# Keys of the first attention and of the self-attention split by halves of the heads

### What is the reference?

```python
x = x + _L0_xattn_ref(_layernorm(x), ctx_1024, mask, Wq, Wk, Wv, Wo)
x = x + _L0_ffn_ref(_layernorm(x), ...)
... # layers 1, 2, 3
# attention of layer 0:
q, k, v = split_heads(q_in @ Wq.T), split_heads(mem @ Wk.T), split_heads(mem @ Wv.T)
scores = einsum('bhqd,bhkd->bhqk', q, k) / sqrt(8)
attn = softmax(where(mem_mask, scores, -inf))
# self-attention inside the last expert block:
x = conv1d(x) + conv_b
q, k, v = split(x @ wqkv.T + bqkv, 3)
x = layernorm(x + softmax(q k^T / sqrt(8)) v @ wo.T + bo)
```

### What does the change do?

Instead of splitting keys by halves of the key tiles (two tiles of keys, all heads), the first attention splits by halves of the heads (all keys, heads 0 to 7 and then 8 to 15). The self-attention, which split all at once, does the same. `HK` has the heads' half as its outermost index, a matmul that makes keys yields 64 columns instead of 128, and there are twice as many of them. The turns of pairs 0 to 3 wait for the first half's low part alone, those of pairs 4 to 7 for the second's. `LEAD` and `PATIENCE` are new, and with them the order on all engines; the estimated time from issue to landing of `mask0` goes from 2.6 to 3.6 in the plan.

```diff
-PATIENCE = 0.000311
+PATIENCE = 0.00028
 LEAD = {
...
-        HK = sb("HK", [P, KT, HEADS, HALF], BF16)
+        HK = sb("HK", [P, 2, KT, HEADS // 2, HALF], BF16)
...
             def first_k_high(i):
...
-                copy(HK[:, 2 * i:2 * i + 2, :, DH * x:DH * y].rearrange("k t h (b e) -> k (t h) b e", e=DH), in_two(bank("first_keys", i), y - x))\
+                copy(HK[:, i, :, :, DH * x:DH * y].rearrange("k t h (b e) -> k (t h) b e", e=DH), in_two(bank("first_keys", i), y - x))\
...
-            def first_keys():
+            def first_keys(g):
                 pe.wait_ge(*loaded("ctx"))
                 pe.wait_ge(*done("natural", "k", 0))
-                for i in range(2):
-                    room("first_keys", i)
+                room("first_keys", g)
                 for k in range(KT):
-                    ins = pe.matmul(bank("first_keys", k // 2)[:, tile(k % 2)], CTX[:, tile(k)], query_weights(5), start=True, stop=True)
+                    ins = pe.matmul(bank("first_keys", g)[:, 64 * k:64 * (k + 1)], CTX[:, tile(k)], query_weights(5)[:, 64 * g:64 * (g + 1)], start=True, stop=True)
                 ins.then_inc(*ends("first_keys"))

             def first_key_rows(i):
                 if i == 0:
                     pe.wait_ge(*done("identity_b"))
                     pe.wait_ge(*done("first_k_mask"))
-                    pe.wait_ge(*done("first_k_low", 1))
+                pe.wait_ge(*done("first_k_low", i // 2))
                 room("first_key_rows", i)
...
-            def own_k_high():
+            def own_k_high(g):
                 x, y = K_HI
-                act.wait_ge(*done("first_key_rows", 3))
-                act.wait_ge(*done("own_keys"))
-                copy(HK[:, 0:NT, :, DH * x:DH * y].rearrange("k t h (b e) -> k (t h) b e", e=DH),
-                     bank("own_keys")[:, 0:SQ].rearrange("k (h e) -> k h e", e=DH).unsqueeze(2).to_broadcast([P, NT * HEADS, y - x, DH]))\
+                if g == 0:
+                    act.wait_ge(*done("first_key_rows", 3))
+                act.wait_ge(*done("own_keys", g))
+                copy(HK[:, g, 0:NT, :, DH * x:DH * y].rearrange("k t h (b e) -> k (t h) b e", e=DH),
+                     bank("own_keys", g)[:, 0:P].rearrange("k (h e) -> k h e", e=DH).unsqueeze(2).to_broadcast([P, HEADS, y - x, DH]))\
...
-            def own_keys():
+            def own_keys(g):
...
                 for k in range(NT):
-                    o = bank("own_keys")[:, tile(k)]
-                    pe.matmul(o, XC[:, tile(k)], query_weights(5), start=True, stop=False, skip_group_check=True)
-                    ins = pe.matmul(o, ONES[:, :], bias_rows("k", 4), start=False, stop=True, skip_group_check=True)
+                    o = bank("own_keys", g)[:, 64 * k:64 * (k + 1)]
+                    pe.matmul(o, XC[:, tile(k)], query_weights(5)[:, some], start=True, stop=False, skip_group_check=True)
+                    ins = pe.matmul(o, ONES[:, :], bias_rows("k", 4)[:, some], start=False, stop=True, skip_group_check=True)
                 ins.then_inc(*ends("own_keys"))

             def own_key_rows(i):
-                pe.wait_ge(*done("own_k_low"))
+                pe.wait_ge(*done("own_k_low", i // 2))
```

More of the change, by code:

```diff
@@ L180 @@
 LEAD = {
[L181 to L196, removed]
+        "c_kept": -76.0, ("c_kept", 0, 0): 652.0, ("c_kept", 3, 1): 652.0, ("divide", 1, 0): 1117.0, "down": -24.0, ("down", 0, 0): -313.0,
@@ new lines @@
+        ("down", 1, 0): -313.0, ("down", 1, 1): -755.0, ("down", 2, 1): -1452.0, "expert": 33.0, "exps": -156.0, ("exps", 4, 0): -337.0,
+        "first_k_copied_v": -756.0, ("first_k_copied_v", 3): -65.0, "first_k_mid": -362.0, "forward_bias": -62.0, "forward_kept": 37.0,
+        ("forward_kept", 2, 0): -1160.0, "gates_turn": 63.0, ("gates_turn", 0, 1): -1160.0, "h": -1.0, ("h", 1, 0): -122.0, "high": -232.0,
+        ("high", 0, 1): 3442.0, "inputs": 41.0, "k_high": -372.0, "k_low": -2447.0, ("k_low", 2): 332.0, "keys": -1967.0, ("keys", 1): 236.0, "load": 35.0,
@@ new lines @@
+        ("load", "ctx"): -1211.0, "low": -55.0, "maxima": -40.0, ("maxima", 1, 0): -696.0, ("maxima", 1, 1): 759.0, ("maxima", 2, 0): -317.0,
+        ("maxima", 3, 0): -490.0, "mid": -157.0, "natural": 133.0, "ones": -318.0, "own_k_mid": 1.0, "own_keys": 2.0, ("own_keys", 1): -141.0,
+        ("query_rows", 1, 1): -398.0, ("query_rows", 3, 0): -183.0, "recip": 68.0, ("recip", 0, 1): 1850.0, ("recip", 1, 0): 1850.0, ("rows", 0, 0): 6.0,
+        ("rows", 1, 1): -739.0, ("rows", 3, 1): -35.0, "scale": -508.0, ("scale", "q", 0): 322.0, ("scale", "q", 3): -129.0, "scores": -600.0,
@@ new lines @@
+        ("scores", 0, 0): -80.0, ("scores", 0, 1): 362.0, ("scores", 1, 1): 18.0, ("scores", 2, 1): -80.0, ("scores", 3, 0): -234.0, ("scores", 3, 1): 125.0,
+        "scores_t": 5.0, ("scores_t", 0, 0): 218.0, ("scores_t", 1, 1): -37.0, ("scores_t", 2, 0): -1180.0, ("shift_rows", 1, 0): -413.0,
+        ("shift_rows", 2, 0): -413.0, ("shift_rows", 3, 1): -413.0, "shifted": -12.0, ("shifted", 2, 1): 7369.0, "summed": -414.0, "sums": -83.0,
+        ("sums", 1, 0): -953.0, ("sums", 1, 1): 2.0, ("sums", 2, 0): -1737.0, ("sums", 3, 0): -953.0, "turn": -134.0, ("turn", 1, 0): 49.0,
@@ L197 @@
+        ("turn", 3, 0): -480.0, "up": -402.0, ("up", 0, 1): -94.0, ("up", 1, 0): -94.0, ("up", 2, 0): -888.0, ("up", 2, 1): -2117.0, ("up", 3, 0): 9.0,
+        "values": 4.0, ("values", 3): -3864.0, "weigh": -85.0, ("weigh", 0, 0): 77.0, ("weigh", 1, 0): 77.0, ("weigh", 1, 1): 617.0, ("weigh", 2, 0): -9.0,
 }
@@ L364, in plan @@
     last = None
-    for name, lag, kb in (("ctx", 1.6, 256.0), ("x", 1.2, 128.0), ("wq0", 1.3, 64.0), ("cols", 1.7, 50.0), ("mask0", 2.6, 1.0)):
+    for name, lag, kb in (("ctx", 1.6, 256.0), ("x", 1.2, 128.0), ("wq0", 1.3, 64.0), ("cols", 1.7, 50.0), ("mask0", 3.6, 1.0)):
         add(("load", name), us=0.47, lag=lag, kb=kb, behind=[last], rank=50.0)
@@ L404, in plan @@
     add(("natural", "k", 0), weights(0, "k"), us=0.35, rank=5.0)
-    add(("natural", "k", 4), weights(4, "k"), ("first_keys",), us=0.355, behind=[("exponentials", 0, 1)])
+    add(("natural", "k", 4), weights(4, "k"), ("first_keys", 1), us=0.355, behind=[("exponentials", 0, 1)])
     for what, a in [("q", a) for a in BIASED_Q] + [("k", 4)]:
@@ L417, in plan @@
             load("mask0") if i < 2 else ("up", 0, 0, 0) if i == NE else None, us=0.5, lag=0.7, kb=EXPERT_KB[l])
-    add(("first_keys",), load("ctx"), ("natural", "k", 0), us=0.893, takes=[("first_keys", i) for i in range(2)], behind=[("warm",)], rank=5.0)
+    for i in range(2):
+        add(("first_keys", i), load("ctx"), ("natural", "k", 0), us=0.48, takes=[("first_keys", i)], behind=[("first_keys", i - 1) if i else ("warm",)], rank=5.0)
     add(("first_k_mask",), load("mask0"), *[("minus", 0, i) for i in range(4)], us=0.23)
     for i in range(2):
-        add(("first_k_high", i), ("first_keys",), *[("minus", 0, n) for n in range(4)], us=copy(768), rank=5.0, behind=[("first_k_high", i - 1)] if i else ())
+        add(("first_k_high", i), ("first_keys", i), *[("minus", 0, n) for n in range(4)], us=copy(768), rank=5.0, behind=[("first_k_high", i - 1)] if i else ())
         add(("first_k_rest", i), ("first_k_high", i), us=vector(256), empties=("first_keys", i), rank=5.0, behind=[("first_k_rest", i - 1)] if i else ())
@@ L427, in plan @@
     for i in range(4):
-        add(("first_key_rows", i), ("first_k_low", 0), ("first_k_low", 1), ("first_k_mask",), ("identity_b",), us=0.446, takes=[("first_key_rows", i)],
+        add(("first_key_rows", i), ("first_k_low", i // 2), ("first_k_mask",), ("identity_b",), us=0.446, takes=[("first_key_rows", i)],
             behind=[("first_key_rows", i - 1)] if i else ())
@@ L590, in own_attention @@
         add(("own",), ("own_part",), ("convolved", 0), us=0.26)
[L591 to L596, removed]
+        for g in range(2):
+            add(("own_keys", g), ("convolved", 0), ("convolved", 1), ("natural", "k", 4), ("spread", "k", 4), ("ones", "rows"), us=0.48,
+                takes=[("own_keys", g)], behind=[("own_keys", g - 1)] if g else ())
+            add(("own_k_high", g), ("own_keys", g), *[("first_key_rows", i) for i in range(4)], us=copy(384), behind=[("own_k_high", g - 1)] if g else ())
+            add(("own_k_rest", g), ("own_k_high", g), us=vector(128), empties=("own_keys", g), behind=[("own_k_rest", g - 1)] if g else ())
+            add(("own_k_mid", g), ("own_k_rest", g), us=0.205, behind=[("own_k_mid", g - 1)] if g else ())
+            add(("own_k_low", g), ("own_k_mid", g), us=vector(128), behind=[("own_k_low", g - 1)] if g else ())
         for i in range(4):
-            add(("own_key_rows", i), ("own_k_low",), us=0.223, takes=[("own_key_rows", i)], behind=[("own_key_rows", i - 1)] if i else ())
+            add(("own_key_rows", i), ("own_k_low", i // 2), us=0.223, takes=[("own_key_rows", i)], behind=[("own_key_rows", i - 1)] if i else ())
```

(47 more changed lines are left out.)

### What did one profiled run look like?

One profiled execution on the slowest core, in us unless ns is written; L12 is line 12 of the kernel. 1 busy time (PEld: TensorE's weight loads), 2 busy tenths in 40 slices (PEclk: granted clock), 3 DMA queues, 4 the chain that ended last, 5 costly groups with the idle time before them and its releaser, 6 DMA issues.

```text
span 274.1 us, 8504 instructions; the slowest of 8 cores (273.7 to 274.7 us)
## 1 busy us (share of the span) xinstructions
PE 261.2 (95%) x3231; PEld 195.6 (71%) x3231; DVE 186.4 (68%) x596; ACT 162.1 (59%) x345; POOL 63.7 (23%) x161
## 2 busy tenths in 40 slices
PE   7999999999999999999999999999999998999993
PEld 3655678999966668999874635999756574554992
DVE  3699977574299985576796693787999833753223
ACT  2848898665756687323347758533477961481661
POOL 9164212032011149031002011451021101110200
PEclk9999999999999999999999999999999999999998
DMA  4566647996749401000366000003800000000000
GB/s 94 204 209 194 153 158 171 256 226 201 218 83 287 87 2 41 0 4 0 115 195 213 4 0 2 2 4 101 262 22 2 2 4 4 0 2 0 2 0 10
DMA packets 11814, 24.21 MB, mean 88 GB/s; under 512 B 2768, under 2 KB 6496, under 8 KB 11488
## 3 DMA queue, kind: packets, MB, share of 16 engines
q1 hardware_dynamic: 11488, 23.55, 30.9%
q10 hardware_dynamic: 288, 0.13, 0.2%
HBM read 21.25 MB, written 2.42 MB: 86 GB/s over the span
## 4 chain that ended last, share of the span: by engine, by line
PE 71%; DVE 12%; issue 9%; ACT 5%; POOL 2%; POOLq 0%; DVEq 0%; ACTq 0%
PE PS L1654 18%; PE PS L1665 11%; PE PS L1602 9%; DVE NM L1245 7%; PE PS L1582 6%; PE PS L1464 5%; PE PS L1562 5%; PE PS L1534 3%; PE PS L1579 3%; ACT PT L1051 3%; PE PS L1611 1%; PE PS L1524 1%; PE PS L1624 1%; DVE SEEN L1242 1%; PE PS L1493 1%
## 5 line engine op out<-in xcount | busy, mean ns | idle before, releaser
L1051 ACT ACTIVATE PT<-PS 128x1024 f32<-128x1024 f32 (+2 forms) x72 | 65.6, 944 | 11.7 <-PE PS L1582 9.1
L1245 DVE TENSOR_REDUCE NM<-PS 128x1 f32<-128x512 f32 (+1 forms) x96 | 55.2, 633 | 1.3 <-PE PS L1562 1.2
L1654 PE MATMUL PS<-XNT,W 128*128 128x128 f32 (+1 forms) x384 | 48.6, 277 | 0.5 <-ACT XNT L1007 0.5
L1665 PE MATMUL PS<-W,H 128*128 128x128 f32 (+1 forms) x352 | 48.5, 279 | 0.1
L1654 PEld LDWEIGHTS PS<-XNT,W 128*128 128x128 f32 (+1 forms) x384 | 45.2, 187 | 1.6 <-issue 1.0
L1665 PEld LDWEIGHTS PS<-W,H 128*128 128x128 f32 (+1 forms) x352 | 43.2, 192 | 1.2 <-DVE H L1349 0.6
L1075 ACT ACTIVATE H<-PS,C 128x128 f32<-128x128 f32 x96 | 27.5, 369 | 13.8 <-PE PS L1654 7.8
L1602 PE MATMUL PS<-PT,V 128*32 128x128 f32 (+3 forms) x1088 | 35.2, 271 | 0.2
L1080 ACT ACTIVATE HG<-PS 128x256 f32<-128x256 f32 x40 | 15.2, 383 | 31.0 <-PE PS L1654 27.6
L1464 PE MATMUL PS<-WARM 128*128 128x512 bf16 x101 | 30.0, 408 | 1.4 <-DVE WARM L1165 1.4
L1602 PEld LDWEIGHTS PS<-PT,V 128*32 128x32 f32 x1088 | 27.1, 110 | 5.2 <-issue 1.6
(11 more groups left out here) (191 smaller groups left out, 331.1 us busy)
## 6 DMA issues: line engine op xcount, KB each, us to landing
W<-in_we SPq DMA_DIRECT2D x16, 512.0 KB, 4.3
W<-in_we SPq DMA_DIRECT2D x8, 544.0 KB, 5.1
W<-in_we SPq DMA_DIRECT2D x8, 384.0 KB, 4.3
k_rows<-KPARTS SPq DMA_DIRECT2D x6, 192.0 KB, 3.1
KOPS<-k_rows SPq DMA_DIRECT2D x6, 192.0 KB
WA<-in_wattn SPq DMA_DIRECT2D x4, 256.0 KB, 5.2
k_rows<-KPARTS SPq DMA_DIRECT2D x6, 128.0 KB, 4.7
KOPS<-k_rows SPq DMA_DIRECT2D x6, 128.0 KB
```

Of the source, the lines that this page charges most:

```text
L1051: act.activation(o, x, ACT.Exp, scale=SCALE).then_inc(*ends("exps"))
L1245: dve.tensor_reduce(m, x, AX.X, ALU.max).then_inc(*ends("maxima"))
L1654: ins = pe.matmul(o[0:z, tile(2 * i + j)], W[:, wslot(l, e), w:w + z], x, start=True, stop=True)
L1665: ins = pe.matmul(bank("y", l, t, e)[:, 0:P], H[0:z, v % 4, j, :], W[0:z, wslot(l, e), w:w + P], start=(c == 0), stop=(c == last_chunk(l)) ...
```

### How fast was the old version?

| what | value |
|---|---|
| time, median of 3 | 277.63 us (277.34 to 278.53) |
| profiled execution, its own time | 277.74 us |
| span of the slowest core in it | 274.7 us |
| TensorE matmul busy, core 4 | 261.2 us (95%), 30.0 us of it dummy matmuls |
| VectorE, ScalarE, GpSimd busy | 186.4, 162.1, 63.7 us |
| idle of ScalarE before key splits of the first attention | 4.7 us |

### What did the forecast say?

In both places TensorE was taken to wait for keys and queries being split on ScalarE and VectorE, elsewhere to be nearly full. 277.6 - 1.0 (start) - 0.5 (self-attention) = 276.1 us; 276.0 us was predicted, range 273.8 to 278.4.

### Did it help?

Run time went up by 0.87%.

The changed kernel is slower: 281.78 us against 279.53 us of the kernel before (medians of 22 executions of each), ratio 1.0087 with a 95% interval of 1.0053 to 1.0121. 276.0 us was forecast, counted from 277.6 us, a median of three executions of the kernel before.

The account below looks back on a forecast made before the run.

Parts of the forecast that it names:

- an error of 1.5 us to either side: All stages, TensorE already nearly full in them: the new order has no term and is taken as 1.5 us either way.
- The start, forecast 1.0 us earlier: First attention: two of four key-turn groups run ahead of the query turns, so first scores and maxima start about 1 us earlier.
- VectorE binds the stage behind: Stage behind the first scores: VectorE, busy 17.51 of 18.00 us, bounds it, so the gain of about 1 us is kept.
- The self-attention, forecast 0.5 us: Self-attention key split: halves free ScalarE some 0.3 us earlier, the query then binds, VectorE gets three more instructions; 0.5 us counted.
- The way to the other side: Middle of the kernel: new priorities open waits for exponentials or expert weights, costing 3 us against 1.5 gained: 279.1 us.

### Why was the prediction wrong?

It forecast 276.0 us, faster by 1.6 us; the kernel became slower by 0.9% (ratio 1.0087).

**The main cause.** It treated the new order of all engines as an error of 1.5 us to either side. This step failed. It gave the order a size without a term, and nothing in it stood for what the loads do to TensorE's clock and instructions. The new order lets weight loads run on the DMA engines (busy share 0.51 to 0.84 from 84 to 100 us, against 0.47 to 0.60 before) while TensorE goes through short matmuls, and with that the number of disturbed cores, those with a lowered mean clock (under 0.994), more than doubles: 110 of 176 (62%) against 23 to 28% in the kernel before. An execution with such a core takes 281.8 us, against 278.0 us in the one execution with none. That the placement of the loads is the cause is shown by the changed kernel with all its work and bytes, in which only two points of the load queue wait longer (one weight load from 26 to 30 us, and all from 81 us on until 101 us): it took 276.44 us, against 281.03 us of the kernel before on the same chip (277.4 us in its executions without a disturbed core), and no core of 72 was disturbed. Holding the later point alone gave 277.44 us, with 2 of 72. With twelve of its weight loads cut to a row instead, it took 278.77 us, with 20 of 80.

How the loads do it is shown in part. They delay the fetch of TensorE's own next instructions: in two profiles of the changed kernel TensorE stands up to 2.2 us at the end of a block of 256 instructions, in places where it waits for no data, in 11 of 16 cores at 33 or 90 us, and in the kernel before none stands there for more than 0.2 us. With both points held no core stands there. In one of these 11 the granted clock fell to half for 3.4 us as well, and that core ended 3.2 us late; in the others it stayed full. That the many clock falls of the executions that were not profiled come in the same way is argued. In two other orders of these steps the clock also fell behind ordinary waits for data of 0.2 to 0.7 us.

**The start, forecast 1.0 us earlier.** Keys split by heads did let their turns run ahead of those of the queries, 2.05 us earlier. But the step took the queries' path as unmoved. In the new order ScalarE copies the values (0.60 us) and a middle part of the keys (0.62 us) ahead of the transposed rows from which the queries are made, so those are turned at 12.88 us instead of 12.00. From the first key matmul to the first scores it takes 8.58 and 8.77 us in two profiles, 8.85 before: the term is at most 0.3 and not 1.0 us. That VectorE binds the stage behind and would keep a gain was never put to the test.

**The self-attention, forecast 0.5 us.** The step said that halves take the keys off the last place and that the query would bind, and then still counted a gain. They did not leave the last place. The smaller key copies (0.49 us for 0.81) freed ScalarE, but six VectorE instructions of 0.28 us stand where three of 0.42 stood, interleaved with the query's, and the second half of the keys is ready for its turns only at 237.5 us. TensorE runs these turns (0.62 us) and then the scores at 238.1 us, although the query's copies end at 237.9 us. From the first key matmul to the first scores it takes 5.36 us against 5.25: 0.1 us lost.

**The way to the other side** was a loss of 1.5 us, to 279.1 us, by waits for exponentials or expert weights that the new order opens. The loss was 2.25 us, so its size was not far off, but that is luck: the cores that nothing disturbs span 274.7 us, as before (274.5 to 274.6), which leaves no room for a new wait of 3 us.

**What was right** is small: the change is no loss where no core is disturbed. Such executions take 277.4 to 277.6 us before, and 276.4 us in the changed kernel with its loads held; with the same twelve loads cut in both kernels, 277.7 and 276.45 us. In the profiles 0.6 us of the former stand at the end of the core (273.76 against 274.34 us, medians), 0.3 us at the first scores. So a gain of about 1 us is there when the loads are out of the way, near the forecast 1.5, but most of it isn't in the two places where it was forecast, and no run says where it is.

Two runs with one part of the change each (the split with the old constants, 296.44 us; the new constants with the old split, 292.32 us) do not share the loss out, since both gave orders unlike either kernel's.

### What carries over to other kernels?

In an unrolled kernel the instructions are a transfer like any other: where TensorE goes through many short matmuls, hold large loads back that are not yet needed, and look at the latency of the instruction packets before and after a change of the load order. A standstill with no releaser, in the middle of matmuls that have no wait between them, is the sign. And where eight cores end together, count how often a core is disturbed over many executions: one profile of each kernel showed spans of 273 to 275 us for nearly all cores, while 57 to 62% of the cores over all executions of the changed kernel were disturbed. What the loads do shows in the median and the counts over all executions, not in the fastest ones. Constants tuned for a list scheduler belong to one set of steps; half of such a change can't be tried by keeping the other half's constants.

### What did the runs show of the hardware?

TensorE's instructions arrive in packets of 16 KB on a queue of their own (q8: 27 packets, 0.44 MB, in the changed kernel's page), and the standstills lie on one grid of 256 instructions. The packet for the next block landed 0.7 us after the crossing with the DMA engines nearly idle (the block needed at 90 us, loads held) and up to 13.0 us after it under weight loads (the block needed at 72 us); TensorE went on 1.3 to 1.6 us after a late landing. The Trainium skill's page "Runtime: NRT & Kernel Launch", section "Instruction fetch mechanics", has the engine fetch the next 16 KiB block of 256 instructions by a DMA queue of its own while it executes the current one; by that rule, the trace agrees, in packet size and in the grid. The same section calls the cost of a boundary mostly hidden; here up to 2.2 us of it were not, and this measurement decides.

A standstill of 2.08 us went with 3.4 us at half clock in one core (34.7 to 38.1 us), one of 1.16 us with 6.8 us at half clock in another, one of 2.24 us with none: the standstill itself costs its length, the clock only sometimes. Nor does a fall need a standstill: eight of the 12 falls in the kept profiles follow waits for data alone.
